# Routing in four parts with single scatters, deeper load rings, bounded registers, and head copies on ScalarE

## The chip, the core and the metric

The kernel runs on one core of a Trainium2 chip. The metric is device microseconds of one execution; the kernel before takes 514.94 us (median of 3 runs, 513.12 to 515.80). One further execution was taken by the hardware profiler, and all rows come from it.

## The reference

A decoder layer in float32 for 16 batches of 128 tokens, 128 features each.

```python
x = layernorm(x + attn(x))          # 16 heads of 64, rotary, softmax, w_out + b_out
x = layernorm(x + xattn(x, ctx))    # one head, causal mask, softmax(dots / sqrt(128)) @ ctx
x = layernorm(x + ffn(x))           # mixture of experts, below

logits = (x @ gate_w + gate_b) / 0.9
topk_vals, topk_idx = top_k(logits, 2)
gate_probs = softmax(where(keep, logits, -inf))        # over the two kept of 8 experts
h   = gelu(einsum('bsd,edf->bsef', x, w1) + b1)        # 512 hidden
out = einsum('bse,bsed->bsd', gate_probs, einsum('bsef,efd->bsed', h, w2) + b2)
return layernorm(out) * ln_g + ln_b
```

## The kernel before

The kernel is one program with an order written out by hand for each of five engines: TensorE, VectorE (`dve`), ScalarE (`act`), GpSimd (`pool`) and SyncE (`sp`, which issues the loads). They wait for each other by semaphores, and each runs its own instructions strictly in their order.

**Turns.** The attention layers run as a software pipeline of turns, b = -3 to 18. In turn b, batch b+1 is projected to queries, keys and values, batch b has its scores and exponentials, batch b-1 its values and out-projection, batch b-2 the cross attention's scores, and b-3 the rest and the router. A turn has four slots, 0 to 3; at the end of each, `drain(b, slot)` hangs in further work: routing, scatters, and in turns 16 to 18 the first twelve expert tiles.

**Heads.** TensorE sums the probabilities times the values into a PSUM bank, eight heads at a time. `heads_copy` (VectorE, L785) brings the bank into SBUF, twice a batch; the second copy releases the out-projection (`matmul` L1342, sixteen instructions in the rows, on `headsT` and `wout`). ScalarE in each slot copies transposed probabilities (`probsT_copy` L533) and transposed rotary queries or keys (`rotT_copy` L538), and makes four exponentials (`exps` L526).

**Routing.** VectorE picks two experts for each token (`choose`), counts how many tokens of earlier batches chose the same, takes a rank from a TensorE sum (`take_ranks`) and makes slot addresses (`make_rows`). GpSimd scatters each batch's tokens, twice, by an indirect DMA (`scatter`, L628), into DRAM lists ordered by expert (`x_slots`). That is done in three parts (`ROUTED`): batches 0 to 7 in turn 12, 8 to 10 in turn 14, 11 to 15 in the tiles. `list_tiles` then gives each tile of 128 slots its row and its expert; group 0 (batches 0 to 10) has 29 tiles, group 1 has 17.

**Tiles.** For tile u SyncE loads the tokens (`x_in`, L424) and the expert's first weight (`w_in`, L426), each into a ring of `RING` = 4 buffers; TensorE transposes the tokens of tile u+2 (L1232), multiplies tile u+1 by the first weight (L1242), ScalarE applies gelu (L492), TensorE multiplies tile u by the second weight (L1254), VectorE adds the bias (L913), GpSimd stores the rows to `y_tokens` by an indirect DMA (`send`, L658). The expert's number, read by `value_load` into a register, sets the address of the weight on each engine. The load of tile 29, the first of group 1, waits for all scatters of that group.

**End.** From tile 33 on, SyncE loads both results of each token (`y_pair`, L436), and VectorE mixes them and makes the two last normalisations.

The address of a weight from a register is made by register instructions just ahead of the matmul:

```python
e = pe.value_load(expert_of[g][0:1, t:t + 1])
...
ins = pe.matmul(oe_ps[u % 2], g_sb[:, u % 2, f, :], w2_sb[:, bass.ds(e * F + f * D, D)], ...)
```

Of the kernel before, what the change touches and what calls it, by code (L numbers as in the profile page):

```python
# [14 lines left out]
B, N, D = 16, 128, 128  # L15
# [22 lines left out]
ROUTED = [(0, 8), (8, 11), (11, B)]  # L38
GROUP_OF = [0, 0, 1]
# [10 lines left out]
RING, LEAD = 4, 3  # L50
# [43 lines left out]
def decoder_kernel(nc, x, ctx_kv, ln_gamma, ln_beta, w_qkv, w_out, b_out, gate_w, gate_b,  # L94
                   w1, b1, w2, b2, ffn_g, ffn_b, rope, masks, route, out):
    with ExitStack() as stack:
# [117 lines left out]
        w1_in = sb("w1_in", [128, RING, F])  # L214
# [111 lines left out]
        s_gsteps = [sem(f"gating_{c}_steps_done") for c in range(3)]  # L326
        s_choice = [sem(f"choice_{c}_steps_done") for c in range(3)]
        s_summed = sem("earlier_batches_summed")
        s_rank = sem("ranks_made")
        s_rsteps = [sem(f"row_{c}_steps_done") for c in range(3)]  # L330
# [3 lines left out]
        s_scattered = [sem(f"x2_scattered_{c}") for c in range(3)]  # L334

        s_x_in = [sem(f"tile_x_loaded_{n}") for n in range(RING)]
        s_w1_in = [sem(f"tile_w1_loaded_{n}") for n in range(RING)]
# [29 lines left out]
        def _(sp):  # L367
# [49 lines left out]
            def load(u):  # L417
                g, t = group_of(u)
                n = u % RING
                row = sp.value_load(row_of[g][0:1, t:t + 1])  # L420
                e = sp.value_load(expert_of[g][0:1, t:t + 1])
                after(sp, s_xt, u - RING + 1)
                after(sp, s_y, u - RING + 1)
                sp.dma_start(x_in[:, n, :], x_slots[g][bass.ds(row, SLOTS), :]).then_inc(s_x_in[n], 16)  # L424
                after(sp, s_h, 2 * (u - RING) + 2)
                sp.dma_start(w1_in[:, n, :], w1.rearrange("e d f -> (e d) f")[bass.ds(e * D, D), :]).then_inc(s_w1_in[n], 16)  # L426
# [17 lines left out]
            sp.wait_ge(s_scattered[0], SCATTERED[0])  # L444
            sp.wait_ge(s_scattered[1], SCATTERED[1])
            for u in range(LEAD):
                load(u)
            for u in range(LEAD, ALL_TILES):
                if u == FIRST[1]:
                    sp.wait_ge(s_tiles, 2)  # L450
                    sp.wait_ge(s_scattered[2], SCATTERED[2])
# [18 lines left out]
        def _(act):  # L470
# [25 lines left out]
            def begin():  # L496
# [3 lines left out]
                e = act.value_load(expert_of[0][0:1, 0:1])  # L500
# [3 lines left out]
            def tile(u):  # L504
                if u + 1 < ALL_TILES:
# [3 lines left out]
                    e = act.value_load(expert_of[g][0:1, t:t + 1])  # L509
# [25 lines left out]

            def rotT_copy(b, r, c):
# [4 lines left out]
            def iteration(t):  # L541
# [3 lines left out]
                if t.has(0):  # L545
                    rotT_copy(b, t.ring(0), 2)
                    exps(b, 0)
# [23 lines left out]
                if t.has(1):  # L571
                    rotT_copy(b + 1, t.ring(1), 0)
                if t.has(0):
# [33 lines left out]
        def _(pool):  # L607
# [14 lines left out]
            def scatter(c, n):  # L622
# [4 lines left out]
                for j in range(2):  # L627
                    pool.indirect_dma_start(out=x_slots[g], out_offset=bass.IndirectOffsetOnAxis(ap=rows[:, j, n:n + 1], axis=0),  # L628
                                            in_=x_all[:, n, :], in_offset=None).then_inc(s_scattered[c], 16)
# [31 lines left out]
            def drain(b, slot):  # L661
                if (b, slot) == (B, 0):
                    gate_exp(1)
                    shift(0)
                    shift(1)
# [3 lines left out]
            def iteration(t):  # L669
# [9 lines left out]
                if b == 13:  # L679
                    gate_exp(0)  # L680
                    scatter(0, 1)
                if b == 14:
                    scatter(0, 5)
                if b == 15:
                    scatter(1, 8)
# [12 lines left out]
                if b == 13:  # L698
                    scatter(0, 2)
                if b == 14:  # L700
                    scatter(0, 6)
                if b == 15:
                    scatter(1, 9)
# [11 lines left out]
                if b == 13:  # L715
                    scatter(0, 3)
                if b == 14:
                    scatter(0, 7)
                if b == 15:
                    scatter(1, 10)  # L720
# [9 lines left out]
                if b == 12:  # L730
                    scatter(0, 0)
                if b == 13:
                    scatter(0, 4)
# [4 lines left out]
            for u in range(EARLY_TILES, ALL_TILES):  # L738
                send(u)
                if u == LATE + 2:  # L740
                    gate_exp(2)
# [695 lines left out]
```

## Time and profile before

| | |
|---|---|
| median of 3 runs | 514.94 us |
| profiled execution | 511.23 us, of it 509.4 us span |
| PE (matmul) busy | 421.4 us, 83% |
| DVE busy | 316.7 us, 62% |
| ACT busy | 294.6 us, 58% |
| POOL busy | 292.3 us, 57% |
| DMA | 40.94 MB, mean 80 GB/s |

Busy is the time in which an engine ran an instruction, PE for TensorE's matmuls, PEld for its weight loads (they overlap), DVE for VectorE, ACT for ScalarE, POOL for GpSimd, SP for SyncE. The granted clock of TensorE (PEclk) is 1.00 at full speed. The span is that of the program on the core; the execution's time has another 1.8 us around it. Steady turns run to about 219 us, the routing turns to 306, the expert tiles from 319 to 486, and the last mix to the end.

### The profile page before, as it was taken

What the parts mean: (1) busy time and instruction counts of PE and PEld (TensorE: products, weight loads), DVE (VectorE), ACT (ScalarE), POOL (GpSimd) and SP (SyncE); (2) the same over time, 40 slices, a digit from 0 to 9 for tenths busy, and PEclk for the clock granted to TensorE, in tenths of its full rate; (3) what the DMA queues carried; (4) which work ended last, traced back from release to release, by engine and by line L of the source; (5) the groups of instructions that cost most, each with busy time, mean ns of one, the idle gap of its engine ahead of it and who ended that gap; (6) DMA issues with size and microseconds to landing.
All of it is one profiled execution on the core that took longest, in us unless ns stands there. A gap on an engine that the chain in (4) does not pass through costs nothing.

```text
span 509.4 us, 11540 instructions
## 1 busy us (share of the span) xinstructions
PE 421.4 (83%) x3061; PEld 357.4 (70%) x3061; DVE 316.7 (62%) x1042; ACT 294.6 (58%) x1026; POOL 292.3 (57%) x373
## 2 busy tenths in 40 slices
PE   3999999999999999998996969576887688676800
PEld 1788888888888888887885857465676577565600
DVE  6667778988898898889775873123224111068634
ACT  4486677777677777766664453457455455355500
POOL 3977675757766675675798764323324744145421
PEclk9999999999999999999997895799999999899965
DMA  8898000000000000000000000333344445643520
GB/s 253 311 399 268 1 7 6 1 7 6 2 7 7 7 1 6 6 2 7 16 24 29 23 27 25 108 83 107 97 126 138 153 138 132 208 126 97 142 83 26
DMA packets 31619, 40.94 MB, mean 80 GB/s; under 512 B 4035, under 2 KB 20453, under 8 KB 31557
## 3 DMA queue, kind: packets, MB, share of 16 engines
q1 hardware_dynamic: 28864, 34.87, 22.7%
q0 software_dynamic: 2496, 5.25, 2.8%
q8 instruction: 28, 0.46, 0.4%
q14 instruction: 35, 0.28, 0.2%
q10 hardware_dynamic: 196, 0.08, 0.1%
HBM read 24.84 MB, written 15.34 MB: 79 GB/s over the span
## 4 chain that ended last, share of the span: by engine, by line
PE 64%; DVE 10%; DMA 8%; issue 5%; POOL 4%; ACT 3%; DVEq 2%; SPq 1%; ACTq 1%; POOLq 0%
PE ps L1178 12%; PE ps L1186 7%; DMA x_in<-x_slots 6%; PE ps L1342 6%; PE ps L1254 6%; PE ps L1198 6%; PE ps L1242 5%; PE ps L1152 5%; PE ps L1129 4%; PE ps L1131 4%; PE ps L1130 4%; PE ps L1232 1%; ACT probs L526 1%; DVEq L912 1%; PE ps L1302 1%
## 5 line engine op out<-in xcount | busy, mean ns | idle before, releaser
L658 POOL DMA_INDIRECT y_tokens<-y_out,y_to x46 | 45.3, 985 | 88.2 <-DVE y_out L913 87.0
L526 ACT ACTIVATE probs<-ps,negmax 128x128 f32<-128x128 f32 x256 | 90.6, 380 | 6.9 <-DVE negmax L775 6.9
L492 ACT ACTIVATE g_sb<-ps,vec_cols 128x128 f32<-128x128 f32 x184 | 65.6, 367 | 42.2 <-PE ps L1242 38.7
L533 ACT ACTIVATE probsT<-ps 128x512 f32<-128x512 f32 x64 | 38.3, 598 | 79.1 <-PE ps L1186 79.1
L1178 PE MATMUL ps<-rotT 64*128 64x128 f32 x512 | 75.8, 290 | 0.6 <-ACT rotT L538 0.5
L1178 PEld LDWEIGHTS ps<-rotT 64*128 64x128 f32 x512 | 63.4, 192 | 14.2 <-issue 7.8
L1254 PE MATMUL ps<-w_sb,g_sb 128*128 x368 | 70.3, 301 | 0.6 <-issue 0.4
L643 POOL TENSOR_TENSOR probs<-probs,rden 128x512 f32<-128x512 f32 x64 | 66.5, 1040 | 3.0 <-DVE rden L780 3.0
L638 POOL TENSOR_TENSOR rot<-rope_cos,rope_sin 128x256 f32<-128x256 f32 x64 | 46.6, 728 | 29.8 <-DVE rope_sin L770 29.5
L912 DVE TENSOR_TENSOR y_to<-x_in,routes 128x1 uint32<-128x1 f32 x46 | 8.1, 175 | 88.0 <-PE ps L1254 84.2
L1242 PE MATMUL ps<-xT,w_in 128*128 128x128 f32 x368 | 59.0, 285 | 1.0 <-ACT g_sb L492 1.0
L1254 PEld LDWEIGHTS ps<-w_sb,g_sb 128*128 128x128 f32 x368 | 52.5, 193 | 8.7 <-issue 3.1
L526 ACT ACTIVATION_READ_ACCUMULATOR probs<-ps,negmax 128x1 f32 x256 | 56.5, 221 | 0.0
L775 DVE TENSOR_REDUCE negmax<-ps 128x4 f32<-128x512 f32 x64 | 43.8, 684 | 11.9 <-PE ps L1178 11.8
L1242 PEld LDWEIGHTS ps<-xT,w_in 128*128 128x128 f32 x368 | 50.0, 198 | 1.5 <-issue 1.2
L254 POOL TENSOR_TENSOR norm_rstd<-norm_veps,half 128x1 f32<-128x1 f32 (+2 forms) x36 | 21.6, 601 | 46.4 <-DVE norm_veps L248 46.4
L1129 PE MATMUL ps<-wqkv_hi,xn_hi 128*128 128x512 f32 x96 | 45.2, 471 | 2.8 <-POOL xn_lo L694 1.5
L1186 PE MATMUL ps<-ident,probs 128*128 128x128 f32 x256 | 44.2, 298 | 3.7 <-POOL probs L643 3.7
L639 POOL TENSOR_TENSOR rot<-rope_cos,rope_sin 128x256 f32<-128x256 f32 x64 | 46.7, 729 | 0.0
L770 DVE TENSOR_TENSOR rope_cos<-ps,ropes 128x512 f32<-128x512 f32 x64 | 43.6, 681 | 4.1 <-PE ps L1131 3.7
L770 DVE TENSOR_TENSOR rope_sin<-ps,ropes 128x512 f32<-128x512 f32 x64 | 43.5, 679 | 0.0
L538 ACT ACTIVATE rotT<-ps 128x512 f32<-128x512 f32 x64 | 38.0, 594 | 6.6 <-PE ps L1152 6.6
(142 smaller groups left out, 838.9 us busy)
## 6 DMA issues: line engine op xcount, KB each, us to landing
w_in<-in_L_ffn_w_dram SPq DMA_DIRECT2D x46, 256.0 KB, 2.8
x_slots<-zeros SPq DMA_DIRECT2D x8, 748.0 KB, 10.2
x_in<-x_slots SPq DMA_DIRECT2D x46, 68.0 KB, 1.9
x_slots<-zeros SPq DMA_DIRECT2D x8, 340.0 KB, 12.1
w_sb<-in_L_attn_w_qkv_dram SPq DMA_DIRECT2D x6, 256.0 KB, 4.5
ctx_in<-in_ctx_dram SPq DMA_DIRECT2D x16, 64.0 KB, 1.9
y_pair<-y_tokens SPq DMA_DIRECT2D x2, 512.0 KB, 5.8
x_all<-in_x_dram SPq DMA_DIRECT2D x1, 896.0 KB, 8.0
```

Of the source, the lines that this page charges most:

```text
L492: ins = act.activation(g_sb[:, u % 2, f, :], h_ps[which][:, j * SLOTS:(j + 1) * SLOTS], ACT.Gelu, bias=vec_cols[:, bass.ds(e * FT + (2 + f ...
L526: e = act.activation(probs[:, t, h, :], score_ps[t % 2][:, h * N:(h + 1) * N], ACT.Exp, bias=negmax[:, t, h:h + 1], accum_out=den[:, t, h: ...
L638: pool.tensor_tensor(o[:, :, 0, :], co[:, :, 0, :], si[:, :, 1, :], ALU.add)
L639: pool.tensor_tensor(o[:, :, 1, :], co[:, :, 1, :], si[:, :, 0, :], ALU.add).then_inc(s_rot, 1)
L643: pool.tensor_tensor(probs[:, t, :, :], probs[:, t, :, :], rden[:, t, :].unsqueeze(2).to_broadcast([128, 4, N]), ALU.mult).then_inc(s_prob ...
L658: pool.indirect_dma_start(out=y_tokens, out_offset=bass.IndirectOffsetOnAxis(ap=y_to[:, n, :], axis=0), in_=y_out[:, n, :], in_offset=None ...
L770: ins = dve.tensor_tensor(dst[:, c % 2, :].rearrange("p (h j) -> p h j", j=HD), p, table, ALU.mult)
L1129: pe.matmul(proj_ps[c % 2], xn_hi[:, r, :], wqkv_hi[:, c, :], start=True, stop=False)
L1178: ins = pe.matmul(score_ps[t % 2][:, j * N:(j + 1) * N], rotT[rows_, r, 0, pair, :], rotT[rows_, r, 1, pair, :], start=True, stop=True)
L1186: ins = pe.transpose(probsT_ps[:, j * N:(j + 1) * N], probs[:, t, j, :], ident[:, :])
L1242: ins = pe.matmul(h_ps[which][:, j * SLOTS:(j + 1) * SLOTS], w1_in[:, n, f * 128:(f + 1) * 128], xT[:, u % 3, :], start=True, stop=True)
L1254: ins = pe.matmul(oe_ps[u % 2], g_sb[:, u % 2, f, :], w2_sb[:, bass.ds(e * F + f * D, D)], start=(f == 0), stop=(f == FT - 1))
```

## The change

1. Routing in four parts: batches 0 to 4 are chosen in turn 9, 5 to 7 in turn 12, 8 to 10 in turn 14, 11 to 15 in tile 13. Each part starts its counts from those of the part before.
2. The scatters are dealt out one at a time by a table over turns 10 to 15; those of group 1 go one behind each store of tiles 16 to 25, in place of two behind each of tiles 16 to 20.
3. `x_in` has 8 buffers, the first weight 6, both 4 before. SyncE issues the pair loads behind load 34 in place of 33.
4. Every `value_load` is told its range. TensorE has one register instruction ahead of each of a tile's second multiplications in place of three (4 a tile for 12), ScalarE likewise 4 for 12, VectorE 2 for 6.
5. `heads_copy` moves from VectorE to ScalarE, behind the rotary copy and ahead of the exponentials of slots 0 and 2.

```diff
-ROUTED = [(0, 8), (8, 11), (11, B)]
-GROUP_OF = [0, 0, 1]
+ROUTED = [(0, 5), (5, 8), (8, 11), (11, B)]
+GROUP_OF = [0, 0, 0, 1]
-RING, LEAD = 4, 3
+RING, LEAD = 8, 4
+W_RING = 6
...
             def load(u):
-                row = sp.value_load(row_of[g][0:1, t:t + 1])
-                e = sp.value_load(expert_of[g][0:1, t:t + 1])
+                row = sp.value_load(row_of[g][0:1, t:t + 1]).with_bounds(min_val=0, max_val=ROWS[g] - SLOTS)
+                e = sp.value_load(expert_of[g][0:1, t:t + 1]).with_bounds(min_val=0, max_val=E - 1)
                 after(sp, s_xt, u - RING + 1)
                 after(sp, s_y, u - RING + 1)
                 sp.dma_start(x_in[:, n, :], x_slots[g][bass.ds(row, SLOTS), :]).then_inc(s_x_in[n], 16)
-                after(sp, s_h, 2 * (u - RING) + 2)
+                after(sp, s_h, 2 * (u - W_RING) + 2)
...
+            def heads_copy(b, r, o):
+                act.wait_ge(s_pv, 2 * b + o + 1)
+                act.activation(headsT[:, r, 4 * o:4 * o + 4, :].rearrange("p a b -> p (a b)"), pv_ps,
+                               ACT.Copy).then_inc(s_heads, 1)
...
                 if t.has(0):
                     rotT_copy(b, t.ring(0), 2)
+                if t.has(-1):
+                    heads_copy(b - 1, t.ring(-1), 0)
+                if t.has(0):
                     exps(b, 0)
...
                 if t.has(1):
                     rotT_copy(b + 1, t.ring(1), 0)
+                if t.has(-1):
+                    heads_copy(b - 1, t.ring(-1), 1)
                 if t.has(0):
                     exps(b, 2)
...
-            def scatter(c, n):
+            def scatter(c, n, j):
...
-                for j in range(2):
-                    pool.indirect_dma_start(out=x_slots[g], ...)
+                pool.indirect_dma_start(out=x_slots[g], ...)
...
             def drain(b, slot):
+                for c, n, j in SCATTER_AT.get((b, slot), []):
+                    scatter(c, n, j)
...
-                if LATE + 4 <= u < LATE + 4 + ROUTED[2][1] - ROUTED[2][0]:
-                    scatter(2, ROUTED[2][0] + u - LATE - 4)
+                if LATE + 4 <= u < LATE + 4 + 2 * (B - ROUTED[3][0]):
+                    i = u - LATE - 4
+                    scatter(3, ROUTED[3][0] + i // 2, i % 2)
...
-            def heads_copy(b, r, o):
-                dve.wait_ge(s_pv, 2 * b + o + 1)
-
-                dve.tensor_copy(headsT[:, r, 4 * o:4 * o + 4, :].rearrange("p a b -> p (a b)"),
-                                pv_ps).then_inc(s_heads, 1)
...
-                if (b, slot) == (12, 0):
-                    choose(0)
+                if (b, slot) in ((9, 0), (12, 0)):
+                    choose(RANKED.index(b))
...
             def hidden(u, which):
-                n = u % RING
+                n = u % W_RING
...
-                e = pe.value_load(expert_of[g][0:1, t:t + 1])
+                e = pe.value_load(expert_of[g][0:1, t:t + 1]).with_bounds(min_val=0, max_val=E - 1)
...
-SUMS = [(PAD, 8, 3), (PAD + 1, 4, 2), (PAD, 5, 3)]
+SUMS = [(PAD, 5, 3), (PAD + 1, 4, 2), (PAD + 1, 4, 2), (PAD, 5, 3)]
-RANKED = [12, 14]
+SCATTER_AT = {(10, 0): [(0, 0, 0)], (10, 1): [(0, 0, 1)], (10, 2): [(0, 1, 0)], (10, 3): [(0, 1, 1)],
...
+              (15, 0): [(2, 8, 0), (2, 8, 1)], (15, 1): [(2, 9, 0), (2, 9, 1)], (15, 2): [(2, 10, 0), (2, 10, 1)]}
+RANKED = [9, 12, 14]
```

Where the change moves instructions, the order on the engines stands as follows. First ScalarE in slot 0 of a steady turn before:

```order
L533 ACTIVATE probsT<-ps 128x512
L538 ACTIVATE rotT<-ps 128x512
L526 ACTIVATE probs,den<-ps,negmax 128x128 x4
L551 ACTIVATE x1ctxT<-ps 128x256
L557 ACTIVATE xn_f<-ps,vec_cols 128x128
L557 ACTIVATE xn_hi<-ps,vec_cols 128x128
```

and the same place after the change:

```order
L535 ACTIVATE probsT<-ps 128x512
L545 ACTIVATE rotT<-ps 128x512
L540 ACTIVATE headsT<-ps 128x512
L528 ACTIVATE probs,den<-ps,negmax 128x128 x4
L561 ACTIVATE x1ctxT<-ps 128x256
L567 ACTIVATE xn_f<-ps,vec_cols 128x128
L567 ACTIVATE xn_hi<-ps,vec_cols 128x128
```

The head copy has come in ahead of the exponentials, and with it all behind them (`xn_hi` among them, from which the next projection is made) stands one copy later on ScalarE.

GpSimd in turn 10, which had no scatter before; `probs` is the normalising of one slot's probabilities, `rot` the rotary product, and this is after the change:

```order
L654 TENSOR_TENSOR probs<-probs,rden 128x512
L639 DMA x_slots<-x_all,rows 16384x136
L649 TENSOR_TENSOR rot<-rope_cos,rope_sin 128x8x32
L650 TENSOR_TENSOR rot<-rope_cos,rope_sin 128x8x32
L702 TENSOR_TENSOR xn_lo<-xn_f,xn_hi 128x128
L654 TENSOR_TENSOR probs<-probs,rden 128x512
L639 DMA x_slots<-x_all,rows 16384x136
```

Each slot of that turn has one scatter behind its probabilities and ahead of the next rotary product.

Last, GpSimd at the scatters of group 1, behind the stores of tiles 14 and 15 (`y_tokens` is a tile's store), before:

```order
L619 TENSOR_TENSOR pair_g<-euler,pair_g 128x5
L658 DMA y_tokens<-y_out,y_to 9984x128 x2
L628 DMA x_slots<-x_all,rows 8192x136 x2
L658 DMA y_tokens<-y_out,y_to 9984x128
L628 DMA x_slots<-x_all,rows 8192x136 x2
```

and after:

```order
L631 TENSOR_TENSOR pair_g<-euler,pair_g 128x5
L669 DMA y_tokens<-y_out,y_to 9984x128 x2
L639 DMA x_slots<-x_all,rows 8192x136
L669 DMA y_tokens<-y_out,y_to 9984x128
L639 DMA x_slots<-x_all,rows 8192x136
```

The pattern goes on for five tiles before and for ten after, so that the last scatter stands five stores later.

## Rows read from the trace of the kernel before

**Rows 1.** Stretches: busy us (xinstructions) of PE, PEld, DVE, ACT, POOL; PEclk, DMA share, GB/s.

```profile
201.63:219.37 17.74, 17.74 (x143) 15.26 (x142) 15.39 (x45) 12.79 (x50) 12.07 (x18) 1.00 0.02 5
219.37:239.64 20.27, 18.86 (x148) 15.81 (x147) 18.08 (x55) 14.28 (x58) 12.62 (x18) 1.00 0.02 5
239.64:259.23 19.59, 19.59 (x143) 16.62 (x142) 15.63 (x51) 11.59 (x44) 14.68 (x19) 0.91 0.05 15
259.23:286.57 27.34, 22.99 (x148) 19.29 (x149) 18.59 (x52) 13.28 (x54) 24.22 (x30) 0.81 0.09 31
286.57:305.77 19.20, 14.94 (x127) 12.69 (x126) 14.12 (x49) 11.02 (x44) 12.74 (x15) 0.97 0.06 20
305.77:318.65 12.88, 11.61 (x56) 9.94 (x56) 4.18 (x20) 4.68 (x21) 6.18 (x8) 0.50 0.09 28
318.65:367.26 48.61, 33.40 (x235) 28.86 (x235) 11.45 (x60) 27.02 (x71) 15.06 (x16) 0.93 0.35 96
367.26:447.40 80.14, 60.84 (x418) 52.75 (x418) 17.25 (x85) 41.34 (x122) 35.08 (x36) 0.98 0.49 147
447.40:485.55 38.15, 28.81 (x194) 24.25 (x194) 26.80 (x136) 18.80 (x55) 18.62 (x19) 1.00 0.46 128
```

**Rows 2.** Timeline of PE, turns 12 to 15: start, us, instruction, [idle before <-releaser].

```profile
238.93 0.66 PE L1222 MATMUL ps<-hot,earlier 128*128 128x64 f32 x4 [1.15 <-DVE headsT L785]
...
239.64 3.54 PE L1342 MATMUL ps<-wout,headsT 128*128 128x128 f32 x16
...
275.74 1.12 PE L1186 MATMUL ps<-ident,probs 128*128 128x128 f32 x4 [3.10 <-POOL probs L643]
...
305.77 3.78 PE L1342 MATMUL ps<-wout,headsT 128*128 128x128 f32 x16 [3.41 <-DVE headsT L785]
```

**Rows 3.** Waits of PE from 367.26 to 485.55: us in total, times, longest.

```profile
PE ps L1232 <- DMA x_in<-x_slots: 25.6, 23, 4.7
PE ps L1210 <- ACT x2T L582: 0.9, 1, 0.9
```

**Rows 4.** Timeline of PE, two clean tiles' starts, and a late load.

```profile
371.34 0.30 PE L1232 MATMUL ps<-ident,x_in 128*128 128x128 f32 x1
...
372.02 0.91 PE L1254 MATMUL ps<-w_sb,g_sb 128*128 x4
...
373.21 0.61 PE L1254 MATMUL ps<-w_sb,g_sb 128*128 x4
...
373.79 0.30 PE L1232 MATMUL ps<-ident,x_in 128*128 128x128 f32 x1
...
441.35 0.48 PE L1232 MATMUL ps<-ident,x_in 128*128 128x128 f32 x1 [4.67 <-DMA x_in<-x_slots]
...
442.47 1.06 PE L1254 MATMUL ps<-w_sb,g_sb 128*128 x4
```

**Rows 5.** Timeline of one steady turn, DVE, ACT and PEld.

```profile
200.55 0.68 DVE L785 COPY headsT<-ps 128x512 f32<-128x512 f32 x1
...
201.18 0.59 ACT L538 ACTIVATE rotT<-ps 128x512 f32<-128x512 f32 x1
...
201.40 1.98 PEld L1342 LDWEIGHTS ps<-wout,headsT 128*128 128x128 f32 x16
...
201.66 0.37 ACT L526 ACTIVATE probs<-ps,negmax 128x128 f32<-128x128 f32 x1
...
213.33 0.46 ACT L557 ACTIVATE xn_hi<-ps,vec_cols 128x128 fp32r<-128x128 f32 x1
...
214.07 0.47 PEld L1152 LDWEIGHTS ps<-ident,rot 128*128 128x128 f32 x4
```

**Rows 6.** Groups by line on POOL: xcount, busy us, mean ns, idle before.

```profile
L628 POOL DMA_INDIRECT x_slots<-x_all,rows x32 | 31.6, 989 | 9.2 <-issue 7.5 <-DVE rows L861 1.1 <-PE ps L1152 0.6
```

**Rows 7.** DMA issues: KB each, median us to landing.

```profile
x_in<-x_slots SPq DMA_DIRECT2D x46, 68.0 KB, 1.9
...
x_slots<-x_all,rows POOLq DMA_INDIRECT x32, 2.3
```

More of the change, by code:

```diff
@@ L333, in decoder_kernel @@
         s_tiles = sem("tile_list_made")
-        s_scattered = [sem(f"x2_scattered_{c}") for c in range(3)]
+        s_scattered = [sem(f"x2_scattered_{c}") for c in range(len(ROUTED))]
         s_x_in = [sem(f"tile_x_loaded_{n}") for n in range(RING)]
-        s_w1_in = [sem(f"tile_w1_loaded_{n}") for n in range(RING)]
+        s_w1_in = [sem(f"tile_w1_loaded_{n}") for n in range(W_RING)]
         s_xt = sem("tile_x_transposed")
@@ L443, in _ @@
             sp.wait_ge(s_tiles, 1)
-            sp.wait_ge(s_scattered[0], SCATTERED[0])
-            sp.wait_ge(s_scattered[1], SCATTERED[1])
+            for c in range(3):
+                sp.wait_ge(s_scattered[c], SCATTERED[c])
             for u in range(LEAD):
@@ L626, in scatter @@
                 pool.wait_ge(s_cleared[g], CLEARED)
[L627 to L629 removed]
+                pool.indirect_dma_start(out=x_slots[g], out_offset=bass.IndirectOffsetOnAxis(ap=rows[:, j, n:n + 1], axis=0),
+                                        in_=x_all[:, n, :], in_offset=None).then_inc(s_scattered[c], 16)
             def rotate(b, c):
@@ L661, in drain @@
             def drain(b, slot):
+                for c, n, j in SCATTER_AT.get((b, slot), []):
+                    scatter(c, n, j)
+                if (b, slot) in ((9, 3), (12, 3)):
+                    gate_exp(RANKED.index(b))
                 if (b, slot) == (B, 0):
-                    gate_exp(1)
-                    shift(0)
-                    shift(1)
+                    gate_exp(2)
+                    for c in range(3):
+                        shift(c)
                 for u in EARLY.get((b, slot), []):
@@ L928, in drain @@
                 if (b, slot) == (14, 1):
-                    choose(1)
-                if (b, slot) == (14, 2):
-                    take_ranks(1)
-                if (b, slot) == (14, 3):
-                    make_rows(1)
+                    choose(2)
+                if b in RANKED and slot == 2:
+                    take_ranks(RANKED.index(b))
+                if b in RANKED and slot == 3:
+                    make_rows(RANKED.index(b))
+                if (b, slot) in ((10, 1), (13, 1)):
+                    gate_pair((b - 10) // 3)
                 if (b, slot) == (15, 0):
@@ L949, in iteration @@
                     row_max(b, 0)
-                if t.has(-1):
-                    heads_copy(b - 1, t.ring(-1), 0)
                 if t.has(-4):
@@ L987, in iteration @@
                     row_max(b, 2)
-                if t.has(-1):
-                    heads_copy(b - 1, t.ring(-1), 1)
                 if t.has(-4) and b != 14:
@@ L1373, in _ @@
                 if u == LATE + 2:
-                    ranks(2)
+                    ranks(3)
 VECTOR_LOWS, POOL_LOWS = [0, 2, 3], [1, 4, 5]
```

78 lines of the change are left out of this document (25 added, 53 removed), and 4 rows, old and new, of the table SCATTER_AT.

## The prediction

> **What bounds the kernel now.** I read the table of stretches first, then the engines' own timelines in one turn, then the list of waits and the tiles. The span falls into three stretches that behave differently.
>
> In a steady turn TensorE is the limit: the turn between two out-projections lasts 17.74 us and its matmuls cover all of it, at a granted clock of 1.00, while VectorE works 15.39, ScalarE 12.79 and GpSimd 12.07 [rows 1]. Nothing that another engine does faster can shorten such a turn, and anything that makes TensorE wait lengthens it.
>
> The four turns in which tokens are routed are longer: 20.27, 19.59, 27.34 and 19.20 us [rows 1]. The reader sees why in the idle time behind the rows: VectorE does the routing ahead of its head copy, and TensorE waits 1.15 and 3.41 us for that copy and 3.10 us for a probability tile of GpSimd, which has scatters in its queue [rows 2]. Without any of it the first three would last 17.74 each and the last some 14.4 (it has no projection of a next batch). The losses are 2.53, 1.85, 9.60 and 4.8, together 18.8 us.
>
> In the expert tiles TensorE waits for the tokens' loads: 25.6 us in 23 waits between 367.26 and 485.55 [rows 3]. A tile that finds its tokens loaded takes 373.79 - 371.34 = 2.45 us [rows 4], but the 24 tiles in the 80.14 us from 367.26 on take 3.34 each, and DMA has half of its time free there (share 0.49) [rows 1].
>
> **Term 1, the head copies on ScalarE: +14.9.** VectorE loses two copies of 0.68 us a turn, which no wait of TensorE in a steady turn hangs on [rows 1, 5]; so the gain there is nothing, and cannot be more, since TensorE has no idle time to give back. ScalarE gains them, and places them behind its transposed-rotary copy and ahead of four exponentials. Today the second copy runs on VectorE from 200.55 to 201.23, beside ScalarE's other work, and the out-projection loads its first weights at 201.40, 0.17 later. On ScalarE it cannot start before the slot in which the exponentials now start, 201.66; with the 0.59 us of the equally large copy ahead of it, it ends at 202.25, and the weights are loaded at 202.42. TensorE, which began the matmuls at 201.63, would have been at it by then, so it stands still some 0.8 us [rows 5]. Fourteen such turns make 11.6. The first copy of a turn delays, by half a microsecond, the normalised batch (xn_hi, 213.33 + 0.46 = 213.79); then the turned copy of TensorE at 214.07, which follows it by way of the shared transpose bank, waits about 0.25, thirteen times, or 3.3 [rows 5]. Bounds: 0, if the two engines slide against each other so that the copy is early, and 14.9; I take 14.9, because the rows leave no slack.
>
> **Term 2, routing earlier and in smaller parts: -10.1.** The first eight batches' choice is split, five in turn 9 and three in turn 12; the work of VectorE for five or three batches is smaller than for eight, and the copy that TensorE waited for is no longer behind it. The exponentials still stand behind a row maximum of VectorE, so I keep three quarters of the 2.53, or 1.9, in turn 9 and in turn 12. The scatters go singly. One costs 0.989 + 7.5/32 = 1.22 us on GpSimd [rows 6]; four in a turn make 4.9, beside 12.07 of other work in 17.74 [rows 1], so they fit, and the 3.10 us wait for the probability tile goes. In turn 14 three batches are still chosen in one slot: 2.5. In turn 15 the list of tiles is still made, with six scatters: half of 4.8, or 2.4. Kept: 1.9 + 1.9 + 2.5 + 2.4 = 8.7 of 18.8. Bounds: -18.8 and 0.
>
> **Term 3, from the last batch's out-projection to the first tile load: -1.4.** That stretch of 12.88 us runs at a clock of 0.50 throughout [rows 1], after the 3.41 us wait. A shorter wait should let the clock rise somewhat sooner; bounds -5.8 (11.61 busy at the full clock) and 0. Near 0, because the list of tiles stays where it is.
>
> **Term 4, tiles 0 to 9: -3.0.** Registers with a known range need fewer instructions: 4 in place of 12 a tile on TensorE. The group of matmuls that follows them took 0.91 us, its twin without them 0.61 [rows 4]: 0.30 a tile, ten tiles. Bounds: 0 (hidden behind ScalarE, which works 27.02 of the 48.61 us) and -6 (its own register work gone too).
>
> **Term 5, tiles 10 to 45: -21.4.** Eight buffers for tokens and six for weights in place of four let SyncE load five to six tiles ahead. A load lands in 1.9 us [rows 7], against 2.45 of a tile, so the loads should be there: 24 tiles at 2.45 - 0.15 = 2.3 (half of the 0.30 counted, since the waits for ScalarE take some of it) = 55.2. Beside them: 1.5 for the logits and ranks of the late batches (the largest wait for them is 0.9 [rows 3], the rest their own matmuls). A new stall where group 1 begins: its scatters are now one behind each of tiles 16 to 25, so the last comes after that of tile 25, and the load of tile 29 waits for it, while TensorE wants that load one tile later. A store and a scatter at 1.22 each, 2.3 to land and 1.9 for the load [rows 6, 7] make 6.6, less a tile of 2.3, 4.3; and 0.9 for the slow clock that followed such a stall (two groups of 1.06 in place of 0.61, after 4.67 idle) [rows 4]. The load issued behind those of the pairs brought the 4.67 us wait today [rows 4]; with two to four more tiles loaded ahead I take 2. Last, 12 tiles with the final mix, 38.15 today, with VectorE working 26.80 [rows 1]: between 12 x 2.3 = 27.6 and 38.15; I take the middle, 33. Sum 55.2 + 1.5 + 5.2 + 2 + 33 = 96.9, against 80.14 + 38.15 = 118.3: -21.4. Bounds: -34 (neither stall, and 27.6) and +5 (nothing shorter, and the new stall).
>
> **Sum.** 14.9 - 10.1 - 1.4 - 3.0 - 21.4 = -21.0. The profiled execution took 511.2 us (span 509.4 and 1.8 around it), and gives 490.2. The median of the runs shown is 3.7 us above that execution, so 494 us.
>
> **Rivals.** *A, slower: the clock falls at the new stall of each turn.* After the 1.15 us of idle time at 238.93 the out-projection took 3.54 us [rows 2], and that turn had a mean clock of 0.91 and 19.59 us, 1.85 more than a steady one [rows 1]. If each stall of term 1 did that, 14 turns would cost 26 more: 520. From 12 turns up (21.0 / 1.85 = 11.4) the change is slower than before. For it: the stall stands at the same place. Against it: 23 waits of about 1.1 us in the tiles went with a clock of 0.98 [rows 1, 3]. Chance 0.08. The Trainium skill, "TensorE: Matmul & The Clock Gate", section "A second HAM failure mode: psum-queue depth-cycling", says that micro-idles between groups of matmuls, if they come often enough, make the clock swing between its two levels, and that the throughput suffers from the repeated falls. By that rule A would be the likelier; the tiles' rows do not agree with it, the turn at 239.64 does.
>
> *B: the tiles are held by something else than the ring.* GpSimd's stores and scatters, or SyncE, which waits for matmuls before each weight load, hold a tile at 2.9 us, half way to 3.34. Then term 5 is 24 x 2.9 + 1.5 + 5.2 + 2 + 33 = 111.3, or -7, and the time 508. For it: each weight load still waits for the matmuls of an earlier tile, and 10 scatters now alternate with the stores. Against: DMA and GpSimd (35.08 of 80.14) have room [rows 1]. Chance 0.17.
>
> *C: the out-projection doesn't wait.* ScalarE has 4.95 us of idle time in a turn [rows 1]; if the stall of 0.8 moves the rest of TensorE's turn so that the copy's source is ready earlier against ScalarE, term 1 is 0 and the time 479. Against it: ScalarE's order fixes the copy behind the rotary copy, and that hangs on TensorE itself. Chance 0.13.
>
> **How the numbers follow.** The forecast has 0.62, with a range of its own of 486 to 503: terms 2 and 5 may each miss by some 6. B and C bring the range to 480 to 511, which leaves out A and the far ends. One measurement tells a change from none at about 0.5%, or 2.6 us. Faster takes nearly all of the forecast, all of C and two thirds of B: 0.86. The same, the top of B: 0.06. Slower, A: 0.08.
>
> **What would show it.** In the steady turns: an out-projection with 0.5 to 1 us of idle time ahead of it, released by the head copy of ScalarE, and a turn of 18.5 to 18.9 us; 17.7 would make term 1 wrong and C right, 20 or more at a lower clock would be A. Turns 12 to 15: no wait of 3 us for a probability tile. In the tiles: few waits for token loads before the one where group 1 begins, that one of 4 to 7 us, released by a load behind the last scatter; a tile of 2.3 us. Tiles of 2.9 with waits for loads or for GpSimd would be B. The sum would be wrong first in term 5, whose largest part is one step, 3.34 to 2.3 us a tile.

## The result and the profile after

The changed kernel took 487.54 us (median of 4 runs, 485.64 to 490.32); the kernel before, on the same chip, 515.37. The ratio is 0.947, 95% interval 0.941 to 0.953. The forecast was 494 us, its range 480 to 511. The profiled execution took 485.64 us with a span of 483.8, 25.6 us less than the profiled one before. Of the runs below, one of ring4 (505.78 us) was in a slower state of the chip; its ratio leaves it out.

First the stretches, cut at the same events as before (start:end, length, busy us of PE, PEld, DVE, ACT, POOL, then PEclk, DMA share, GB/s). The first is a steady turn, the second that of turn 9, then turns 12 to 15, the way to the first tile load, tiles 0 to 9, 10 to 33 and 34 to 45.

```profile
155.34:173.97 18.63, 18.03 (x142) 15.13 (x142) 14.37 (x43) 13.77 (x52) 12.04 (x17) 1.00 0.02 5
173.97:193.47 19.50, 18.93 (x147) 15.85 (x148) 15.46 (x48) 14.38 (x55) 11.36 (x17) 1.00 0.02 5
230.72:250.03 19.31, 18.71 (x148) 15.82 (x148) 15.26 (x51) 14.42 (x55) 14.81 (x21) 1.00 0.06 17
250.03:268.64 18.61, 18.08 (x144) 15.15 (x143) 16.50 (x50) 13.14 (x50) 16.87 (x23) 1.00 0.05 16
268.64:288.20 19.56, 18.62 (x149) 15.96 (x149) 15.05 (x47) 13.29 (x52) 15.26 (x19) 1.00 0.05 16
288.20:306.75 18.55, 14.86 (x127) 12.68 (x126) 14.56 (x47) 12.18 (x47) 10.80 (x13) 1.00 0.06 19
306.75:317.32 10.57, 8.09 (x56) 6.89 (x56) 4.42 (x22) 5.68 (x24) 7.96 (x10) 0.84 0.11 34
317.32:360.79 43.47, 31.84 (x237) 29.29 (x238) 10.17 (x58) 25.88 (x72) 14.40 (x16) 0.88 0.48 136
360.79:430.56 69.77, 52.04 (x420) 51.03 (x419) 16.30 (x85) 35.43 (x122) 35.45 (x36) 0.88 0.55 165
430.56:459.62 29.06, 23.21 (x194) 21.91 (x192) 25.89 (x136) 15.80 (x54) 17.36 (x17) 1.00 0.44 122
```

Against [rows 1]: the steady turn went from 17.74 to 18.63 us, the four routing turns from 20.27, 19.59, 27.34 and 19.20 to 19.31, 18.61, 19.56 and 18.55, the way to the first load from 12.88 to 10.57, and the three stretches of tiles from 48.61, 80.14 and 38.15 to 43.47, 69.77 and 29.06. TensorE's clock stayed at 1.00 in the turns.

Why the steady turn is longer stands in ScalarE's timeline of the changed kernel (start, us, instruction) and TensorE's weight loads:

```profile
154.20 0.59 ACT L545 ACTIVATE rotT<-ps 128x512 f32<-128x512 f32 x1
...
154.68 0.60 ACT L540 ACTIVATE headsT<-ps 128x512 f32<-128x512 f32 x1
...
155.16 0.38 ACT L528 ACTIVATE probs<-ps,negmax 128x128 f32<-128x128 f32 x1
```

```profile
149.40 0.42 PEld L1131 LDWEIGHTS ps<-ident,rot 128*128 128x128 f32 x4 [0.28 <-issue]
...
155.34 0.74 PEld L1321 LDWEIGHTS ps<-wout,headsT 128*128 128x128 f32 x6 [0.97 <-ACT headsT L540]
```

The head copy runs from 154.68 to 155.28, between the rotary copy and the exponentials, and the out-projection's first weights go in at 155.34 after 0.97 us without one; before, the copy on VectorE ended 0.17 us ahead of them and there was no gap [rows 5]. The transposed rotary tile waits 0.28 more in the same turn. TensorE's waits over the whole span (us in total, times, longest):

```profile
PE ps L1211 <- DMA x_in<-x_slots: 21.2, 4, 11.6
...
PE ps L1321 <- ACT headsT L540: 8.7, 13, 2.1
```

The waits for token loads are 4, where the kernel before had 26 over its whole span (30.6 us), 23 of them in [rows 3], and yet they are 21.2 us long. What became of them shows in TensorE's timeline in the tiles:

```profile
392.68 0.27 PE L1211 MATMUL ps<-ident,x_in 128*128 128x128 f32 x1
...
394.13 0.61 PE L1233 MATMUL ps<-w_sb,g_sb 128*128 x4
394.58 0.27 PE L1211 MATMUL ps<-ident,x_in 128*128 128x128 f32 x1
...
408.28 0.47 PE L1211 MATMUL ps<-ident,x_in 128*128 128x128 f32 x1 [11.64 <-DMA x_in<-x_slots]
408.54 1.06 PE L1221 MATMUL ps<-xT,w_in 128*128 128x128 f32 x4
...
411.96 0.42 PE L1211 MATMUL ps<-ident,x_in 128*128 128x128 f32 x1
...
414.59 0.27 PE L1211 MATMUL ps<-ident,x_in 128*128 128x128 f32 x1
```

A tile now takes 394.58 - 392.68 = 1.90 us, against 2.45 of a clean one before [rows 4], but ahead of the load of tile 29, the first of group 1, TensorE stands 11.64 us, and its next groups of matmuls take 1.06 us in place of 0.61, at a granted clock of 0.50 from 408.28 to 411.96. GpSimd shows what it waited for:

```profile
402.00 0.96 POOL L669 DMA_INDIRECT y_tokens<-y_out,y_to  x1 [0.30 <-issue]
...
403.27 0.96 POOL L639 DMA_INDIRECT x_slots<-x_all,rows  x1 [0.31 <-issue]
...
404.53 0.96 POOL L669 DMA_INDIRECT y_tokens<-y_out,y_to  x1 [0.30 <-issue]
```

Stores of tiles (`y_tokens`) and scatters (`x_slots`) alternate, one every 1.26 us, with no more than the 0.30 us of issue between them. That is 2.53 us for a pair, while TensorE makes a tile in 1.90. The last scatter ends at 404.23, and SyncE, which waited for it, issues the load 19 us after the one before:

```profile
387.10 0.33 SPq L425 DMA_DIRECT2D x_in<-x_slots  x1
...
406.53 0.33 SPq L425 DMA_DIRECT2D x_in<-x_slots  x1
...
419.68 1.83 SPq L438 DMA_DIRECT2D y_pair<-y_tokens  x3
```

One further wait, 4.45 us, comes behind the three pair loads at 419.68:

```profile
426.79 0.33 PE L1211 MATMUL ps<-ident,x_in 128*128 128x128 f32 x1 [4.45 <-DMA x_in<-x_slots]
```

### The profile page after: what moved, and what is told of

Read it like the earlier page. It is cut to its first block, busy times and chain, and to the rows that moved or that the text cites. A ratio compares the mean times of both kernels' runs of the same rounds, so it can differ in the third digit from the quotient of the medians.

```text
span 483.8 us, 10664 instructions
## 1 busy us (share of the span) xinstructions
PE 400.3 (83%) x3067; PEld 345.1 (71%) x3067; DVE 302.5 (63%) x1026; ACT 299.9 (62%) x1058; POOL 293.8 (61%) x375
## 4 chain that ended last, share of the span: by engine, by line
PE 54%; DVE 11%; ACT 10%; POOL 9%; issue 8%; DMA 5%; SPq 1%; ACTq 0%; DVEq 0%; POOLq 0%
PE ps L1157 11%; PE ps L1321 6%; PE ps L1165 6%; PE ps L1177 6%; PE ps L1221 4%; PE ps L1131 4%; PE ps L1233 4%; PE ps L1108 3%; PE ps L1110 3%; PE ps L1109 3%; POOL y_tokens L669 3%; POOL x_slots L639 3%; ACT probs L528 3%; ACT rotT L545 2%; ACT headsT L540 2%
## 5 line engine op out<-in xcount | busy, mean ns | idle before, releaser
L494 ACT ACTIVATE g_sb<-ps,vec_cols 128x128 f32<-128x128 f32 x184 | 57.4, 364 | 31.2 <-PE ps L1221 30.6
L1157 PE MATMUL ps<-rotT 64*128 64x128 f32 x512 | 74.5, 286 | 0.5 <-ACT rotT L545 0.5
L1157 PEld LDWEIGHTS ps<-rotT 64*128 64x128 f32 x512 | 62.3, 189 | 13.8 <-issue 7.0
L1233 PE MATMUL ps<-w_sb,g_sb 128*128 x368 | 59.6, 288 | 6.2 <-DVE y_out L900 5.2
L1221 PE MATMUL ps<-xT,w_in 128*128 128x128 f32 x368 | 60.1, 290 | 0.7 <-ACT g_sb L494 0.7
L1233 PEld LDWEIGHTS ps<-w_sb,g_sb 128*128 128x128 f32 x368 | 51.4, 203 | 7.5 <-issue 7.5
L1221 PEld LDWEIGHTS ps<-xT,w_in 128*128 128x128 f32 x368 | 52.0, 205 | 1.0 <-issue 1.0
L763 DVE TENSOR_TENSOR rope_cos<-ps,ropes 128x512 f32<-128x512 f32 x64 | 43.5, 680 | 5.7 <-PE ps L1110 5.7
L763 DVE TENSOR_TENSOR rope_sin<-ps,ropes 128x512 f32<-128x512 f32 x64 | 43.5, 679 | 0.0
L1165 PE MATMUL ps<-ident,probs 128*128 128x128 f32 x256 | 42.5, 289 | 0.0
```

The costliest lines, as they stand in the source:

```text
L494: ins = act.activation(g_sb[:, u % 2, f, :], h_ps[which][:, j * SLOTS:(j + 1) * SLOTS], ACT.Gelu, bias=vec_cols[:, bass.ds(e * FT + (2 + f ...
L763: ins = dve.tensor_tensor(dst[:, c % 2, :].rearrange("p (h j) -> p h j", j=HD), p, table, ALU.mult)
L1157: ins = pe.matmul(score_ps[t % 2][:, j * N:(j + 1) * N], rotT[rows_, r, 0, pair, :], rotT[rows_, r, 1, pair, :], start=True, stop=True)
L1165: ins = pe.transpose(probsT_ps[:, j * N:(j + 1) * N], probs[:, t, j, :], ident[:, :])
L1221: ins = pe.matmul(h_ps[which][:, j * SLOTS:(j + 1) * SLOTS], w1_in[:, n, f * 128:(f + 1) * 128], xT[:, u % 3, :], start=True, stop=True)
```

## The experiments

Each ratio is to the kernel before, run on the same chip in the same rounds; medians of different groups of runs differ by up to 4 us for the same kernel, so the ratios are what to compare.

| kernel | median us | ratio, 95% interval |
|---|---|---|
| changed kernel | 487.5 | 0.947 (0.941 to 0.953) |
| heads_dve | 487.8 | 0.950 (0.943 to 0.958) |
| heads_first | 474.7 | 0.924 (0.917 to 0.931) |
| scatter_pairs | 481.8 | 0.938 (0.932 to 0.944) |
| ring4 | 501.6 | 0.980 (0.972 to 0.987) |
| no_bounds | 504.9 | 0.986 (0.980 to 0.992) |
| no_bounds_pe | 494.9 | 0.968 (0.961 to 0.974) |
| old_routing | 496.0 | 0.972 (0.966 to 0.979) |
| before_heads_act | 523.1 | 1.025 (1.016 to 1.035) |
| first_pairs | 465.3 | 0.911 (0.905 to 0.918) |
| first_ten | 464.8 | 0.910 (0.905 to 0.915) |
| late_pairs | 464.6 | 0.908 (0.902 to 0.914) |

**heads_dve: the head copies back on VectorE.**

```diff
-                act.activation(headsT[:, r, 4 * o:4 * o + 4, :].rearrange("p a b -> p (a b)"), pv_ps,
-                               ACT.Copy).then_inc(s_heads, 1)
...
+                dve.tensor_copy(headsT[:, r, 4 * o:4 * o + 4, :].rearrange("p a b -> p (a b)"),
+                                pv_ps).then_inc(s_heads, 1)
```

(Both copies stand on VectorE behind the row maxima of slots 0 and 2, as before.)

> The changed kernel with the head copies back on VectorE in every turn; all else as changed. Theory: the 0.53 us of idle time ahead of the out-projection and the longer turn (18.63 us for 17.74) come from the copy on ScalarE. Then steady turns are 17.74 us again, 12 of them give back 12 x 0.89 = 10.7 us, while in turns 9, 12, 14 and 15 the copy stands behind VectorE's routing again and 2 to 5 us of that are lost: 478 to 482 us. Rival: the turn is longer for another reason (scatters, smaller routing parts), and the copy's place is worth nothing: 487, steady turns still 18.6 us.

The theory held in the steady turns, which took 17.74 us again, and missed in the routing turns. TensorE in turns 9 to 12 of that kernel:

```profile
185.73 0.64 PE L1202 MATMUL ps<-hot,earlier 128*128 128x40 f32 x4 [1.14 <-DVE headsT L769]
...
186.42 3.52 PE L1322 MATMUL ps<-wout,headsT 128*128 128x128 f32 x16
...
208.17 2.05 PE L1322 MATMUL ps<-wout,headsT 128*128 128x128 f32 x16 [2.18 <-DVE headsT L769]
...
245.17 0.62 PE L1202 MATMUL ps<-hot,earlier 128*128 128x24 f32 x4 [1.15 <-DVE headsT L769]
...
245.86 2.03 PE L1322 MATMUL ps<-wout,headsT 128*128 128x128 f32 x16
```

The ranks and the out-projections wait 1.14, 2.18 and 1.15 us for VectorE's head copy, which stands behind the routing; the turns that begin with turn 8's out-projection take 20.10, 21.75, 17.85, 19.84, 18.89, 20.45 and 21.22 us, 140.1 in all, against 132.8 in the changed kernel and 139.6 before. So the gains cancel: turn 8's out-projection comes 7.65 us earlier than in the changed kernel (166.32 for 173.97), and the seven turns behind it take 7.3 longer. The copy's place on ScalarE costs as much in the steady turns as it saves in those with routing.

**heads_first: on ScalarE, but ahead of the probability copy.**

```diff
+                    heads_copy(b - 1, t.ring(-1), 0)
...
                     probsT_copy(b - 1, 2)
...
                     rotT_copy(b, t.ring(0), 2)
...
-                    heads_copy(b - 1, t.ring(-1), 0)
```

(Likewise the second copy, ahead of `probsT_copy(b, 0)`.)

> The changed kernel with the head copies still on ScalarE, but ahead of the copy of the transposed probabilities instead of behind the rotary copy. Theory: what costs is the place in ScalarE's order, since ScalarE has 1.6 us of idle time ahead of the probability copy and the values are summed before that; the copy fits into it, the out-projection no longer waits, and turns are 17.8 us: 14 x 0.85 = 12 us less, 475 us. Rival: ScalarE's additional 1.2 us of work a turn is what costs, wherever it stands (it moves the exponentials and through them GpSimd and TensorE): 485 to 490 us with waits elsewhere in the turn.

As the theory had it: 474.7 us. ScalarE, and TensorE's out-projection behind it:

```profile
145.70 0.60 ACT L540 ACTIVATE headsT<-ps 128x512 f32<-128x512 f32 x1 [0.99 <-PE ps L1177]
...
146.28 0.60 ACT L535 ACTIVATE probsT<-ps 128x512 f32<-128x512 f32 x1
```

```profile
147.22 1.95 PE L1321 MATMUL ps<-wout,headsT 128*128 128x128 f32 x16
```

The copy fits into the idle time (0.99 us of it is still left ahead), the probability copy starts right behind, and the out-projection follows the projection without a wait. The turn behind it:

```profile
147.22:164.78 17.56, 17.56 (x143) 15.22 (x142) 14.11 (x43) 13.87 (x52) 12.07 (x18) 1.00 0.02 5
```

The steady turn is 17.56 us, even 0.18 below that of before and that of heads_dve, where the copy is on VectorE. TensorE reaches the turn's third group of projections 8.90 us behind the out-projection, in heads_dve 9.09, and keeps this lead. So a copy less on VectorE does shorten a steady turn, which the prediction had ruled out; by which wait, no run shows. Not ScalarE's work, but the place in its order, made the 0.89 us of each turn.

**scatter_pairs: group 1's scatters two by two, five stores earlier.**

```diff
-                if LATE + 4 <= u < LATE + 4 + 2 * (B - ROUTED[3][0]):
-                    i = u - LATE - 4
-                    scatter(3, ROUTED[3][0] + i // 2, i % 2)
+                if LATE + 4 <= u < LATE + 4 + (B - ROUTED[3][0]):
+                    for j in range(2):
+                        scatter(3, ROUTED[3][0] + u - LATE - 4, j)
```

> The changed kernel with the ten scatters of group 1 again two behind each of the stores of tiles 16 to 20, not one behind each of tiles 16 to 25. Theory: the 11.6 us wait of TensorE at tile 27 is GpSimd's queue: from tile 16 on a store and a scatter take 2.53 us while a tile of TensorE takes 1.90, and five stores stand ahead of the last scatter. Without these five it ends 5 x 1.26 = 6.3 us earlier: the wait is some 5 us, the kernel 481 us. Rival: the wait is the time that the scatters need to land and the loads behind them need, which the order of the stores doesn't touch: 487 us, or more, since VectorE waits for a free output buffer when the stores come late.

481.8 us: the theory's figure. GpSimd's last scatter, and TensorE's wait behind it:

```profile
399.02 0.95 POOL L639 DMA_INDIRECT x_slots<-x_all,rows  x1 [0.30 <-issue]
```

```profile
404.08 0.48 PE L1211 MATMUL ps<-ident,x_in 128*128 128x128 f32 x1 [4.09 <-DMA x_in<-x_slots]
```

The scatter ends 4.3 us earlier in the span (399.97 for 404.23), in an execution whose tile 9 came 3.3 us later, so 7.6 us earlier against the tiles; the wait fell by as much, from 11.64 to 4.09. It is GpSimd's queue.

**ring4: four buffers again.**

```diff
-RING, LEAD = 8, 4
-W_RING = 6
+RING, LEAD = 4, 3
+W_RING = 4
```

> The changed kernel with four buffers for tokens and four for weights as before (and three loads ahead of the loop); all else as changed, the short register code too. Theory: the deeper rings are what took the waits for token loads away. Then tiles of 1.90 us grow to some 2.8 (3.34 of the kernel before less two times 0.27 of register code), 17 tiles up to the start of group 1 cost 15 us more, of which the wait there (11.6 us, GpSimd's queue, which is then no longer late) gives some 10 back, and 15 tiles behind it cost some 5: 495 to 500 us. Rival: the register code was the larger part, and loads four deep are enough for it: within 3 us of 487.

501.6 us; the theory, and a little more than it said. TensorE's waits there:

```profile
PE ps L1211 <- DMA x_in<-x_slots: 36.0, 26, 6.5
```

Tiles 10 to 45 as one stretch:

```profile
362.04:471.45 109.41, 80.24 (x612) 74.91 (x612) 42.79 (x219) 53.50 (x176) 53.03 (x53) 0.94 0.53 150
```

**no_bounds and no_bounds_pe: the long register code, on all engines and on TensorE alone.**

```diff
-                e = pe.value_load(expert_of[g][0:1, t:t + 1]).with_bounds(min_val=0, max_val=E - 1)
+                e = pe.value_load(expert_of[g][0:1, t:t + 1])
```

(The line of TensorE; no_bounds undoes the same on ScalarE, VectorE and SyncE.)

> The changed kernel without the known ranges: twelve register instructions a tile on TensorE and ScalarE again, six on VectorE; all else as changed. Theory: the tile's period fell from 2.45 us (loads there, kernel before) to 1.90 by the register code alone, 0.55 a tile. Up to the start of group 1 that comes back, but the wait there (11.6 us) gives most of it up again, since GpSimd's queue ends when it does; tiles 0 to 9 lose some 4 and the tiles behind group 1's start some 5: 495 to 499 us, tiles of 2.4 to 2.5 us. Rival: the loads alone made the shorter tile and the register code lies beside other work: within 3 us of 487, tiles of 2.0 us.

> The changed kernel with the known range taken away on TensorE alone (twelve register instructions a tile there; ScalarE, VectorE and SyncE keep the short code). Theory: what the register code costs is on TensorE, where it stands between matmuls, while on ScalarE and VectorE it lies in idle time: nearly all of the 17 us that the change loses without any ranges, so a ratio of 0.975 to 0.99, tiles of 2.4 us. Rival: ScalarE's code delays the gelu for which TensorE waits, and is half or more of it: a ratio of 0.955 to 0.97, tiles of 2.1 to 2.2 us.

TensorE in a tile of no_bounds, then of no_bounds_pe:

```profile
378.92 0.30 PE L1211 MATMUL ps<-ident,x_in 128*128 128x128 f32 x1
...
379.64 0.91 PE L1233 MATMUL ps<-w_sb,g_sb 128*128 x4
...
381.44 0.30 PE L1211 MATMUL ps<-ident,x_in 128*128 128x128 f32 x1
```

```profile
374.92 0.30 PE L1211 MATMUL ps<-ident,x_in 128*128 128x128 f32 x1
...
377.34 0.30 PE L1211 MATMUL ps<-ident,x_in 128*128 128x128 f32 x1
```

The tile is 2.52 and 2.42 us, so its period is TensorE's own code, as the theory had it. Tiles 10 to 45 of no_bounds as one stretch:

```profile
370.31:480.32 110.01, 93.30 (x612) 81.98 (x611) 44.23 (x220) 59.77 (x176) 53.71 (x54) 0.92 0.48 139
```

The whole was more than forecast (504.9 for 495 to 499), and TensorE's part of it about half: 0.0205 of 0.039 in the ratio, each known to some 0.008. So the rival for no_bounds_pe was right on the ratio; its tile of 2.1 to 2.2 us was not seen. Where the other half lies is not shown, since no run has the long code on ScalarE or VectorE alone. From the first load to tile 9 no_bounds takes 52.1 us, no_bounds_pe 49.6 and the changed kernel 43.5, but scatter_pairs, whose code up to there is that of the changed kernel, takes 46.0: differences of 2.5 in this stretch say nothing. In the last twelve tiles, where VectorE works 25.89 of 29.06 us in the changed kernel, the three take 34.1, 30.8 and 29.1. There VectorE idles 0.27 us ahead of most additions of the bias in no_bounds, which over twelve tiles would be 3.2, about the 3.3 between the first two; but TensorE's waits for ScalarE's gelu are longer too (2.0 us for 0.4), and its clock is 0.93 for 1.00.

**old_routing: group 0 routed as before, the rest as changed.**

```diff
-ROUTED = [(0, 5), (5, 8), (8, 11), (11, B)]
+ROUTED = [(0, 8), (8, 11), (11, B)]
...
-RANKED = [9, 12, 14]
+RANKED = [12, 14]
```

(With the scatters of group 0 by two from slot 3 of turn 12 on, as before.)

> The changed kernel with the routing of group 0 as before: eight batches in turn 12 and three in turn 14, scatters by two from turn 12 on; all else as changed (head copies on ScalarE, group 1's scatters singly). Theory of the prediction: the split and the single scatters took 10 to 13 us out of turns 9 to 15, so these turns become long again (turn 14 some 26 us): 496 to 500 us. Rival, which the run with the head copies on VectorE suggests (its turns 9 to 15 sum to 140 us with the new routing, those of the kernel before 139.6 with the old): the gain of these turns is the head copy's leaving VectorE, and the split by itself is worth next to nothing: 486 to 490 us.

496.0 us, the theory; the rival fell. In turn 14 TensorE waits again for a probability tile behind GpSimd's scatters, 2.92 us where it was 3.10 [rows 2]:

```profile
285.19 1.12 PE L1165 MATMUL ps<-ident,probs 128*128 128x128 f32 x4 [2.92 <-POOL probs L654]
```

Turns 9 to 15 sum to 140.7 us. With heads_dve (140.1) and the kernel before (139.6) this says that neither the new routing alone nor the head copies' move alone shortens these turns; both together do, to 132.8. The smaller parts and the single scatters of group 0 go together in every run, so what each of them is worth is not shown.

**before_heads_act: the kernel before with the head copies on ScalarE, and nothing else.**

> The kernel before with one edit alone: the head copies on ScalarE behind the rotary copy. Theory: by itself this part makes the kernel slower, as term 1 of the prediction says: steady turns 18.63 us for 17.74, some 9 us by turn 11, of which the routing turns give 1 to 3 back since VectorE no longer has the copy behind the routing: 6 to 9 us slower than the kernel before (ratio 1.012 to 1.018). Rival: the routing turns gain as much as the steady turns lose: ratio 0.995 to 1.005.

Slower, 1.025: the theory's side, and more than its 1.018, which the interval still holds. The first tile load is 4.9 us later than before; the rest, 8 us, came in the tiles of the profiled execution, 5.5 of it in tiles 0 to 9:

```profile
323.54:377.70 54.16, 38.70 (x235) 34.94 (x235) 10.32 (x58) 27.67 (x72) 13.80 (x14) 0.75 0.32 85
```

The granted clock is 0.75 there, where the kernel before had 0.93 in 48.61 us [rows 1], with the same code of the tiles (turn 16's head copies apart). I have no run that says why it fell. TensorE's waits for the copy:

```profile
PE ps L1342 <- ACT headsT L538: 9.9, 14, 2.3
```

**first_pairs, first_ten, late_pairs: versions that go further.** first_pairs joins heads_first and scatter_pairs. first_ten has heads_first, and

```diff
-RING, LEAD = 8, 4
+RING, LEAD = 6, 4
...
-Y_RING = 6
+Y_RING = 8
...
-                if LATE + 4 <= u < LATE + 4 + 2 * (B - ROUTED[3][0]):
-                    i = u - LATE - 4
-                    scatter(3, ROUTED[3][0] + i // 2, i % 2)
+                if u == LATE + 3:
+                    for i in range(2 * (B - ROUTED[3][0])):
+                        scatter(3, ROUTED[3][0] + i // 2, i % 2)
```

late_pairs is first_ten with

```diff
-                if u == FIRST[1] + LEAD + 1:
+                if u == FIRST[1] + LEAD + 4:
...
-MIX_AT = [33, 36, 40]
+MIX_AT = [35, 38, 41]
```

> Two edits together on the changed kernel: the head copies on ScalarE ahead of the probability copy, and group 1's scatters by two behind the stores of tiles 16 to 20. Theory: they act in different stretches, so they add: 474.7 - 5.7 = 469 us. Rival: the second only moves GpSimd's queue, and the pair loads at the end wait for all stores, so that part of it is given back when the turns are no longer long: 472 to 475 us.

> On the changed kernel: the head copies ahead of the probability copy, all ten scatters of group 1 behind the store of tile 15 before any later store, eight output buffers in place of six so that VectorE needn't wait for the late stores, and six token buffers in place of eight (the weights' six set the lead anyway). Theory: the last scatter ends some 6 us earlier than with pairs, and the wait of TensorE at tile 27 goes from 5.4 us to 0 to 3; the stores behind them end no later than before, since GpSimd's work is the same: 464 to 467 us. Rival: the stores bunched behind the scatters hold VectorE's output buffers and then TensorE, or the pair loads: no faster than with pairs, 469 or more.

> The kernel with the head copies first and the ten scatters together (464.8 us, ratio 0.910), with one more edit: SyncE issues the pair loads three loads later, and the three mixes start at tiles 35, 38 and 41 in place of 33, 36 and 40. Theory: there the wait of 7.4 us at the load of tile 35 came from SyncE standing at the pair loads, which wait for all 29 stores of group 0; three loads further they are done, so 5 to 7 us go, and 1 to 3 come back at the end, because the last mix moves together with the tiles: 459 to 462 us (ratio 0.898 to 0.904). Rival: VectorE's mixes are the limit of the last tiles and start later now: 464 to 467 us.

first_pairs took 465.3 us on a chip on which the kernel before took 511.9, so a ratio of 0.911, where the two edits' ratios, 0.976 and 0.991 of the changed kernel, multiply to 0.916: they add. first_ten was no faster beyond the intervals. Its wait at group 1 is gone, and another has taken its place: SyncE, then TensorE:

```profile
391.09 0.33 SPq L427 DMA_DIRECT2D w_in<-in_L_ffn_w_dram  x1
...
397.46 1.48 SPq L438 DMA_DIRECT2D y_pair<-y_tokens  x3
...
400.11 0.36 SPq L425 DMA_DIRECT2D x_in<-x_slots  x1
```

```profile
404.51 0.47 PE L1211 MATMUL ps<-ident,x_in 128*128 128x128 f32 x1 [7.37 <-DMA x_in<-x_slots]
```

SyncE stands from 391.09 to 397.46 for the last stores before the pair loads, and the token load behind them comes late: 7.37 us. late_pairs was still no faster, 464.6 us for the 459 to 462 of its theory. The wait became shorter and moved to the load of tile 38, and behind it VectorE works almost without a pause:

```profile
409.06 0.48 PE L1211 MATMUL ps<-ident,x_in 128*128 128x128 f32 x1 [4.01 <-DMA x_in<-x_slots]
```

```profile
413.10:439.02 25.92, 18.01 (x143) 16.75 (x141) 23.16 (x121) 11.38 (x39) 14.97 (x15) 0.96 0.34 94
```

From tile 36 to the last one VectorE works 23.16 of 25.92 us and TensorE 18.01; the mixes' instructions stand between those of the tiles in VectorE's order. Against first_ten, tiles 10 to 33 take 9.2 us less (50.1 for 59.2) and the last twelve 8.5 more (37.6 for 29.1), 4.0 of them in the wait. The rival held in its time, and in part in its reason.

## Why the prediction was right

**Term 1, head copies on ScalarE (+14.9).** Right in mechanism and nearly in size: the first out-projection came 0.98 us later, that of turn 8 7.8 later, a steady turn costs 0.89, and with as much for each of the seven turns behind turn 8 it is 14.0. The 0.53 us of idle time and the 0.28 of the rotary tile are the two waits it named. Its sum has a slip: fourteen times the 0.79 us that its rows give is 11.1, not 11.6. And its "the gain there is nothing, and cannot be more" does not hold: heads_first shows 0.18 a turn. heads_dve and before_heads_act show the term from both sides, and heads_first that it hangs on the place in the order alone. Rival C, no wait, fell. So did A: eleven out-projections waited 0.53 us each, and the granted clock from the first of them to turn 15's was 1.00. The Trainium skill, "TensorE: Matmul & The Clock Gate", section "A second HAM failure mode: psum-queue depth-cycling", tells of a kernel whose clock swings because TensorE idles briefly and often between groups of matmuls; the rows of these turns, with their 0.53 us at a clock of 1.00, do not show that.

**Term 2, routing (-10.1).** From turn 8's out-projection to turn 15's the time fell from 139.60 to 132.78, 6.8 us; with the 0.89 of term 1 in each of the seven turns, which the term must have made good, 13.0. heads_first, which has no such wait, needs 128.4 there, 11.2 less than before. The prediction counted both causes in one term, the new routing and the copy that no longer stands behind it. By the same reckoning the copy's move alone (old_routing, 140.7) takes 5.1 out of these turns and pays 6.2 back in term 1, the new routing alone (heads_dve, 140.1) takes out nothing, and only both together are worth more than they cost.

**Term 3 (-1.4)** measured -2.3, with a clock of 0.84 for 0.50. Together, the first tile load came 1.3 us earlier, where the terms said 3.4 later.

**Term 4, tiles 0 to 9 (-3.0)** measured -5.1 in the profiled execution; in scatter_pairs and old_routing, with the same code there, the stretch takes 46.0 and 43.9, so it is -2.6 to -5.1. **Term 5, tiles 10 to 45 (-21.4)** measured -19.5. That it came out so near is luck, since its parts missed by more and cancelled. The steps that failed in it:
- A tile took 1.90 us and not 2.3. The step "half of the 0.30 counted" was too small: the short code is worth 0.55, all that a clean tile has over 1.90, and none of it lay behind ScalarE. no_bounds_pe, where TensorE alone has the long code, brings 0.52 of it back. The 0.30 was read from one group of matmuls against "its twin without them", but by the kernel's code both groups have register instructions ahead of them: the next tile's transposition, too, starts 0.58 us behind the second group before [rows 4] and 0.45 after (394.58 - 394.13).
- The new wait at group 1 was forecast at its place, for its reason, and at less than half its size: 11.64 us for 4.3, and 2.5 of slow clock for 0.9 (the next two tiles took 3.68 and 2.63 us). The step "TensorE wants that load one tile later" took GpSimd to keep up with the stores. It does not: two DMAs at 1.26 are 2.53 a tile against 1.90, so over ten tiles it falls behind by some 6 us. The faster tile made this wait longer: scatter_pairs confirms the queue.
- The wait behind the pair loads was 4.45, not 2, and the last twelve tiles took 29.06, not 33.

**How the two edits of the tiles go together.** From the first load to the last store address the tiles took 166.9 us before, 155.2 with the short code alone (ring4), 162.1 with the deep rings alone (no_bounds), 142.3 with both (the last three with all else as changed). 11.7 and 4.8 make 16.5, but both make 24.6. That is no proof that they help each other: 5.8 of the 8.1 left over stand in tiles 0 to 9 (48.6, 45.8, 52.1 and 43.5), where the granted clock differs too (0.93, 0.83, 0.84 and 0.88) and before_heads_act, with the tiles' code of before, took 5.5 more than the kernel before. In tiles 10 to 45 the four are 118.3, 109.4, 110.0 and 98.8: 8.9 and 8.3 make 17.2, and both make 19.5, a difference no larger than such scatter. And no run has neither edit with all else as changed. What the rows show is what stops each alone: with four buffers a faster tile runs into the loads (26 waits), and with deep rings the long code holds it at 2.4 to 2.5. B, a tile held by something else, fell as to the ring, and had a point in GpSimd.

## What to carry to other kernels

Where an engine's instructions run strictly in order, moving work to an idler engine is decided by the instruction behind which it is placed: look for that engine's idle stretch that begins when the data is ready, and put it there. When one edit shortens a period, work out every other engine's time per period against the new one, not the old: GpSimd's 2.53 us had room in 3.34 and none in 1.90. Where two edits lift two limits of one loop, compare them stretch by stretch: over the whole of the tiles these two seemed worth more together, and most of that stood in a stretch whose clock varied.

## What was not expected of the hardware

Register instructions between matmuls are not free: eight more a tile on TensorE alone (no_bounds_pe) made it 2.42 us for 1.90, about 0.07 each. And idle time of one length was followed by different clocks: in heads_dve TensorE stood 1.14 us ahead of turn 9's ranks, and the out-projection behind them took 3.52 us at a granted clock of 0.54; it stood 1.15 us ahead of turn 12's, and the out-projection took 2.03 at 1.00; after 2.18 us it took 2.05 at 1.00. How long TensorE had stood just before does not decide alone. A profile of the tiles is therefore not to be read to less than some 2.5 us: that much lies between scatter_pairs and the changed kernel in tiles 0 to 9, with the same code, and the clock there was 0.82 and 0.88.
